# One tick or step of difference: stage schedules of a fused twelve-sublayer decoder on one core

### What is the reference?

```python
x = ln(x + L0_attn(x)); x = ln(x + L0_xattn(x, ctx))
# integer FFN: weights are integers with zero point 128 and one scale a row
W = (wq - 128) * scale[:, None];  x = ln(x + down(silu(gate(x)) * up(x)))        # hidden size 704
x = ln(x + L1_attn(x)); x = ln(x + L1_xattn(x, ctx))
# quantised FFN, hidden size 1024
xn = (x - mean) / sqrt(var + 1e-8);  s = 127 / max|xn|;  xq = clip(round(s * xn), -128, 127) / s
x = ln(x + (silu(xq @ sign(Wg).T) * (xq @ sign(Wu).T)) @ sign(Wd).T)
# cumulative attention (own residual inside), then the decayed recurrence over the 64 tokens of a sequence
x = ln(x + L2_attn(x))
no = max(o, u + k); A = exp(o - no); E = exp(u + k - no);  y = (A * p + E * v) / (A * q + E)
no2 = max(w + o, k); A2 = exp(w + o - no2); E2 = exp(k - no2);  p, q, o = A2 * p + E2 * v, A2 * q + E2, no2
x = ln(x + y)                                                                   # k = x, v = ctx
# fp8 linear, y = bf16(fp8(x / xs) @ fp8(W / ws).T * xs * ws) + bias
x = ln(x + L2_ffn(x))
x = ln(x + L3_attn(x))                                                          # 16 heads of 128, alibi bias
# context attention: 16 query heads, 4 key heads of 128, q and k with RMS norm, additive mask
x = ln(x + L3_xattn(x, ctx))
# bit-linear FFN, hidden size 1024: h = clip(LN(v) * 128 / max|LN(v)|) * max|LN(v)| / 128, weights ternary
x = ln(x + bitlinear(gelu(bitlinear(x, w_fc)), w_proj))
```

### What was edited?

In the integer FFN, the turn of x moves ahead of the down projection in TensorE's step. In the quantised FFN, every piece behind `p0_dve` comes a step later, so a tile is quantised in one step and turned in the next. The same is done in the bit-linear FFN, where the normalising of x also moves from DVE to ACT and POOL makes one more [128, 1] value for it. In the decayed recurrence, `args_dve`, `exp_act`, `stats_dve` and `scale_act` come a tick earlier, and DVE's list is in another order. In the fp8 linear, all pieces come a tick later. In the context attention, the first context tiles are loaded ahead of the biases and of `wo`, and ACT's list has `turn_act` ahead of `square_act`. `SECTIONS` is adapted.

```diff
@@ -769,10 +769,12 @@
         w = self.wd[0:rest, full, :]
         v.scalar_tensor_tensor(w, w.bitcast(I32), -128.0, self.sd[0:rest, :], ALU.add, ALU.mult).then_inc(self.dequantised.sem, 1)
 
-    def p0_pe(self, pe, t, s):
+    def turn_x_pe(self, pe, t, s):
         if first(t):
             self.enter(pe, 0)
         self.head_pe(pe, t, s, self.bT)
+
+    def gates_pe(self, pe, t, s):
         pe.wait_ge(self.xT_ready.sem, self.xT_ready.all(t))
         if first(t):
             pe.wait_ge(self.dequantised.sem, self.dequantised.done)
@@ -823,7 +825,7 @@
 
     def programs(self):
         return {
-            "pe": [(2, self.p2_pe), (0, self.p0_pe)],
+            "pe": [(0, self.turn_x_pe), (2, self.p2_pe), (0, self.gates_pe)],
             "act": [(1, self.p1_act), (0, self.p0_act)],
             "dve": [(3, self.p3_dve), (1, self.p1_dve), (3, self.tail_scale)],
             "pool": [(3, self.tail_pool)],
@@ -1587,10 +1589,10 @@
 
     def programs(self):
         return {
-            "pe": [(2, self.down_pe), (1, self.p1_pe), (2, self.down_project), (0, self.p0_pe)],
-            "act": [(2, self.down_act), (1, self.p1_act), (0, self.p0_act)],
-            "dve": [(3, self.p3_dve), (0, self.in_stats), (1, self.p1_dve), (0, self.p0_dve), (3, self.tail_scale)],
-            "pool": [(3, self.tail_pool), (0, self.in_pool)],
+            "pe": [(3, self.down_pe), (2, self.p1_pe), (3, self.down_project), (1, self.p0_pe)],
+            "act": [(3, self.down_act), (2, self.p1_act), (1, self.p0_act)],
+            "dve": [(4, self.p3_dve), (0, self.in_stats), (2, self.p1_dve), (0, self.p0_dve), (4, self.tail_scale)],
+            "pool": [(4, self.tail_pool), (0, self.in_pool)],
             "sp": [],
         }
 
@@ -1626,8 +1628,12 @@
         self.rs2 = [wk(f"hidden_rstd{s}", [P, 1]) for s in (0, 1)]
         self.hq = wk("hidden_clipped", [P, H])
         self.shift2 = [wk(f"hidden_shift{s}", [P, 1]) for s in (0, 1)]
-        self.clip1, self.clip2 = st("quantised", 7), st("quantised_hidden", 6)
+        self.clip1, self.clip2 = st("quantised", 6), st("quantised_hidden", 6)
         self.h_normed = st("h_normed")
+        self.x_normed = st("exped")
+        self.n_shift_ready = st("maxed")
+        self.xns = [wk(f"x_normed{s}", [P, D]) for s in (0, 1)]
+        self.n_shift = [wk(f"in_shift{s}", [P, 1]) for s in (0, 1)]
         self.h_mv, self.h_factor = st("h_mv_ready"), st("h_factor", 3)
         self.h_sum = st("h_summed", 2)
         self.geluted = self.gated = st("gated", 2)
@@ -1695,10 +1701,25 @@
         def free():
             if begun(t - 2):
                 dve.wait_ge(self.x_turned.sem, self.x_turned.all(t - 2))
-        dve.wait_ge(self.n_rstd_ready.sem, self.n_rstd_ready.all(t))
-        link = Links(dve.wait_ge, self.clip1, t)
-        link(self.nc.vector.tensor_scalar(self.xn[:], self.p.x_all[:, t.index, :], self.n_mv[s][:, 0:1], self.n_rstd[s][:, 0:1], ALU.subtract, ALU.mult))
-        self.clip(link, self.xn[:], self.q1[:], self.xc[s][:], free)
+        dve.wait_ge(self.x_normed.sem, self.x_normed.all(t))
+        self.clip(Links(dve.wait_ge, self.clip1, t), self.xns[s][:], self.q1[:], self.xc[s][:], free)
+
+    def in_pool(self, pool, t, s):
+        pool.wait_ge(self.n_mv_ready.sem, self.n_mv_ready.all(t))
+        pool.tensor_tensor(self.n_ve[s][:], self.n_mv[s][:, 1:2], self.eps[:], ALU.add).then_inc(self.n_ve_ready.sem, 1)
+        pool.wait_ge(self.n_ve_ready.sem, self.n_ve_ready.all(t))
+        if begun(t - 2):
+            pool.wait_ge(self.x_normed.sem, self.x_normed.all(t - 2))
+        pool.tensor_tensor(self.n_rstd[s][:], self.n_ve[s][:], self.p.minus_half[:, 0:1], ALU.pow).then_inc(self.n_rstd_ready.sem, 1)
+        pool.wait_ge(self.n_rstd_ready.sem, self.n_rstd_ready.all(t))
+        pool.tensor_scalar(self.n_shift[s][:], self.n_mv[s][:, 0:1], self.n_rstd[s][:, 0:1], -1.0, ALU.mult, ALU.mult).then_inc(self.n_shift_ready.sem, 1)
+
+    def normx_act(self, act, t, s):
+        act.wait_ge(self.n_shift_ready.sem, self.n_shift_ready.all(t))
+        if begun(t - 2):
+            act.wait_ge(self.clip1.sem, self.clip1.all(t - 2))
+        self.nc.scalar.activation(self.xns[s][:], self.p.x_all[:, t.index, :], ACT.Identity, bias=self.n_shift[s][:, 0:1],
+                                  scale=self.n_rstd[s][:, 0:1]).then_inc(self.x_normed.sem, 1)
 
     def p0_pe(self, pe, t, s):
         pe.wait_ge(self.clip1.sem, self.clip1.all(t))
@@ -1769,10 +1790,10 @@
 
     def programs(self):
         return {
-            "pe": [(4, self.down_pe), (1, self.p1_pe), (4, self.down_project), (0, self.p0_pe)],
-            "act": [(4, self.down_act), (2, self.norm_act), (1, self.p1_act), (0, self.p0_act)],
-            "dve": [(5, self.p4_dve), (0, self.in_stats), (3, self.p2_dve), (0, self.p0_dve), (1, self.p1_dve), (5, self.tail_scale)],
-            "pool": [(5, self.tail_pool), (0, self.in_pool), (1, self.p1_pool)],
+            "pe": [(5, self.down_pe), (2, self.p1_pe), (5, self.down_project), (1, self.p0_pe)],
+            "act": [(5, self.down_act), (3, self.norm_act), (2, self.p1_act), (0, self.normx_act), (1, self.p0_act)],
+            "dve": [(6, self.p4_dve), (0, self.in_stats), (4, self.p2_dve), (0, self.p0_dve), (2, self.p1_dve), (6, self.tail_scale)],
+            "pool": [(6, self.tail_pool), (0, self.in_pool), (2, self.p1_pool)],
             "sp": [],
         }
 
@@ -2203,9 +2224,9 @@
         at = self.FIRST
         return {
             "pe": [(at, self.turn_x_pe), (at + 13, self.turn_y_pe)],
-            "act": [(at, self.turn_x_act), (at + 7, self.exp_act), (at + 15, self.scale_act)],
-            "dve": [(at + 14, self.stats_dve)] + [(at + 5 + i, self.args_dve(i)) for i in range(2)] +
-                   [(at + 8, self.y_dve(0)), (at + 9, self.y_dve(1)), (at + 12, self.y_dve(2))],
+            "act": [(at, self.turn_x_act), (at + 6, self.exp_act), (at + 14, self.scale_act)],
+            "dve": [(at + 12, self.y_dve(2)), (at + 4, self.args_dve(0)), (at + 5, self.args_dve(1)), (at + 13, self.stats_dve),
+                    (at + 8, self.y_dve(0)), (at + 9, self.y_dve(1))],
             "pool": [(at + 8, self.values_pool), (at + 14, self.tail_shift_pool)],
             "sp": [(at, self.load_sp)],
         }
@@ -2218,7 +2239,7 @@
 
     EPS = 1e-6
     TICKS = 12
-    Y, SUM, SCALE = 4, 5, 6
+    Y, SUM, SCALE = 5, 6, 7
     unused = ("x_turned", "xT_ready")
 
     def __init__(self, plan, weights, source):
@@ -2345,9 +2366,9 @@
 
     def programs(self):
         return {
-            "pe": [(self.Y, self.make_y_pe), (0, self.turn_x_pe)],
-            "act": [(self.SCALE, self.scale_act), (self.Y, self.scale_y_act), (1, self.copy_x_act)],
-            "dve": [(self.SUM, self.sum_dve), (0, self.round_x_dve)],
+            "pe": [(self.Y, self.make_y_pe), (1, self.turn_x_pe)],
+            "act": [(self.SCALE, self.scale_act), (self.Y, self.scale_y_act), (2, self.copy_x_act)],
+            "dve": [(self.SUM, self.sum_dve), (1, self.round_x_dve)],
             "pool": [(self.SUM, self.tail_shift_pool)],
             "sp": [],
         }
@@ -2428,7 +2449,7 @@
         B = p.bank
         self.bA, self.bR, self.bS, self.bW, self.bT, self.bY = (B[0], B[1], B[2]), B[3], p.ps[:, 4:6, :], (B[4], B[5]), B[6], B[7]
         self.turns = Turns(p, "turn_bank", self.NT, self.TICKS,
-                           {"x8": 0, "x": self.TURN_X, **{f"probs{k}": self.PROBS[k] for k in (0, 1)}, **{f"y{i}": self.TURN_Y[i] for i in range(4)}})
+                           {"x8": 1, "x": self.TURN_X, **{f"probs{k}": self.PROBS[k] for k in (0, 1)}, **{f"y{i}": self.TURN_Y[i] for i in range(4)}})
         self.x_copied = st("x_copied")
         self.made = st("made", 12)
         self.squared, self.ss_ready = st("squared", self.N), st("ss_ready", self.N)
@@ -2828,11 +2849,6 @@
         return {0: self.emptied.end(end, 5), 1: self.emptied.end(end), 2: self.turned_out.end(end), 3: self.biased.end(end, 1), 4: self.biased.end(end, 1),
                 5: self.y_out.end(end), 6: self.y_out.end(end), 7: self.summed.end(end, 1)}
 
-    def setup_sp(self, sp):
-        for tensor, source in self.late:
-            sp.dma_start(tensor[:], source).then_inc(self.late_in.sem, 16)
-        sp.dma_start(self.wo[:], self.p.ins["L3_xattn_Wo"].rearrange("(h p) n -> p h n", p=P)).then_inc(self.wo_in.sem, 16)
-
     def setup_dve(self, dve):
         dve.wait_ge(self.late_in.sem, self.late_in.done)
         self.nc.vector.tensor_scalar(self.kw[:], self.kraw[:], self.HD ** -0.5, None, ALU.mult).then_inc(self.kw_ready.sem, 1)
@@ -2845,6 +2861,11 @@
             sp.wait_ge(self.made.sem, self.made.at(t - 2, 2))
         sp.dma_start(self.cT[s][:, :, 0:P], self.p.ctxT_tiles[:, t.index, :, :]).then_inc(self.c_loaded.sem(t), 16)
         sp.dma_start(self.cT[s][:, :, P:P + SEQ], self.p.ctxT_tiles[:, t.index, :, 0:SEQ]).then_inc(self.c_loaded.sem(t), 16)
+        if first(t):
+            for tensor, source in self.late:
```

(11 more changed lines are left out.)

### What does the profiler show before the change?

The page is one execution under the profiler, slowest core; times in us unless marked ns, Lnnn a source line. Parts: engine busy times, 40 slices in busy tenths (PEclk is TensorE's granted clock), DMA queues, the critical chain, the costliest instruction groups (busy, mean ns, idle before and its releaser), DMA issues.

```text
span 4795.0 us, 87756 instructions
## 1 busy us (share of the span) xinstructions
PE 4434.6 (92%) x32596; PEld 3115.7 (65%) x32643; DVE 3241.5 (68%) x6057; ACT 2078.8 (43%) x4422; POOL 1522.6 (32%) x3073
## 2 busy tenths in 40 slices
PE   8998998899989988888699999999997999999898
PEld 6776887455546677777366666666664666666666
DVE  5667227788878688888555555555554677666698
ACT  4544113355544333333355555555543444444343
POOL 1111004434412233333344444444432323333222
PEclk9999999899999999999899999999998999999999
DMA  1013003444420200000000000000001000000000
GB/s 45 2 28 91 1 1 71 102 91 91 91 60 1 75 8 8 8 8 8 31 1 1 1 1 1 1 1 1 1 1 57 9 10 8 9 8 7 3 16 18
DMA packets 118790, 117.08 MB, mean 24 GB/s; under 512 B 22688, under 2 KB 110560, under 8 KB 113248
## 3 DMA queue, kind: packets, MB, share of 16 engines
q1 hardware_dynamic: 116656, 108.45, 8.8%
q10 hardware_dynamic: 1712, 3.02, 0.2%
HBM read 93.85 MB, written 16.78 MB: 23 GB/s over the span
## 4 chain that ended last, share of the span: by engine, by line
PE 78%; DVE 14%; issue 4%; ACT 3%; POOL 1%; DMA 1%; SPq 0%; ACTq 0%; POOLq 0%; DVEq 0%
PE banks L2491 14%; PE banks L2888 6%; PE banks L1303 5%; PE banks L2741 5%; PE banks L3105 4%; PE banks L1966 4%; PE banks L789 4%; PE banks L1286 3%; PE banks L1179 2%; PE banks L2005 2%; PE banks L2557 2%; PE banks L818 2%; PE banks L2974 2%; PE banks L3074 1%; PE banks L2657 1%
## 5 line engine op out<-in xcount | busy, mean ns | idle before, releaser
L301 POOL TENSOR_TENSOR var_eps<-mean_var,ln_eps 128x1 f32<-128x1 f32 x384 | 79.3, 206 | 1017.7 <-DVE mean_var L297 938.6
L1343 ACT ACTIVATE exps<-banks 128x512 f32<-128x512 f32 x512 | 284.7, 595 | 218.3 <-PE banks L1286 218.2
L1191 DVE TENSOR_REDUCE neg_max<-banks 128x4 f32<-128x1024 f32 x256 | 309.4, 1210 | 86.3 <-PE banks L1179 86.1
L2512 ACT ACTIVATE squares<-banks 128x512 f32<-128x512 f32 x256 | 152.9, 597 | 440.5 <-PE banks L2491 440.5
L2545 DVE TENSOR_TENSOR q_normed<-banks,factors 128x512 f32<-128x512 f32 x256 | 176.3, 689 | 229.3 <-POOL factors L2535 229.3
L2929 ACT ACTIVATE squares<-q_normed 128x512 f32<-128x512 f32 x160 | 100.8, 630 | 402.6 <-DVE q_normed L2919 402.6
L1966 PE MATMUL banks<-yT,w_swiglu 128*128 128x128 f32 x2048 | 267.8, 291 | 1.5 <-ACT yT L1950 1.3
L2535 POOL TENSOR_TENSOR factors<-mean_squares,minus_half 128x4 f32<-128x4 f32 x256 | 258.5, 1010 | 21.5 <-POOL mean_squares L2531 0.3
L1966 PEld LDWEIGHTS banks<-yT,w_swiglu 128*128 128x128 f32 x2048 | 260.7, 207 | 3.7 <-ACT yT L1950 1.5
L2491 PE MATMUL banks<-wq,x_turned 128*128 128x512 f32 x512 | 248.8, 608 | 3.2 <-ACT x_turned L2471 1.9
L2741 PE MATMUL banks<-w_proj,yT 128*128 128x256 f32 x1024 | 242.2, 380 | 3.4 <-ACT yT L2724 3.3
(11 more groups left out here) (379 smaller groups left out, 11083.2 us busy)
## 6 DMA issues: line engine op xcount, KB each, us to landing
contextT<-in_ctxT SPq DMA_DIRECT2D x96, 128.0 KB, 2.5
parts_context<-parts SPq DMA_DIRECT2D x96, 64.0 KB, 2.5
parts_x<-parts SPq DMA_DIRECT2D x96, 64.0 KB, 2.0
stack<-parts_context SPq DMA_DIRECT2D x32, 192.0 KB
stack<-parts_x SPq DMA_DIRECT2D x32, 192.0 KB
stack<-in_c_fill SPq DMA_DIRECT2D x8, 640.0 KB, 14.8
context<-in_ctx SPq DMA_DIRECT2D x64, 64.0 KB, 2.2
context<-in_ctx SPq DMA_DIRECT2D x32, 128.0 KB, 2.3
```

Of the source, the lines that this page charges most:

```text
L1191: v.tensor_reduce(self.mx[s][:, :, 2 * i:2 * i + 2].rearrange("p h g -> p g h"), self.bM[i % 2].rearrange("p g (h c) -> p g h c", h=DH), A ...
L1343: self.nc.scalar.activation(self.e[n % 8][:], self.bE[self.slot(t, n) % 2].rearrange("p (l c) -> p l c", l=DH), ACT.Exp, scale=self.TOK ** ...
```

### What were the times without the change?

| what | value |
|---|---|
| time, median of 3 runs | 4793.36 us (4789.65 to 4793.59) |
| profiled execution, its own time | 4796.86 us |
| its span | 4795.0 us |
| mean granted TensorE clock | 0.972 of full speed |
| busy: PE, PEld, DVE, ACT, POOL | 92%, 65%, 68%, 43%, 32% |
| integer FFN, 430 to 721 us: PE, DVE, ACT busy | 269.67, 94.00, 53.29 us of 291 |
| quantised FFN, 1400 to 1635 us | 213.22, 180.17, 96.75 us of 235 |
| cumulative and decayed, 1660 to 2225 us | 497.30, 459.59, 206.79 us of 565, granted clock 0.94 |
| fp8 and alibi, 2333 to 3578 us | 1210.23, 713.86, 636.87 us of 1245 |
| context attention, 3640 to 4450 us | 784.42, 556.82, 332.89 us of 810 |
| bit-linear FFN, 4525 to 4770 us | 225.78, 227.18, 108.03 us of 245 |

### Faster or slower?

Change in run time: -3.2%.

| what | before | after |
|---|---|---|
| time, median of 4 runs | 4791.81 us (4789.65 to 4793.59) | 4637.52 us (4635.82 to 4642.01) |
| ratio of the times, 95% interval | | 0.9678 (0.9663 to 0.9694) |
| profiled execution, its own time | 4796.86 us | 4635.98 us |
| its span | 4795.0 us | 4634.2 us |
| mean granted TensorE clock | 0.972 | 0.981 |

The kernel became 3.2% faster, 154 us. I forecast 4678 us, a gain of 115, and a range that ended at 4645; so it ended outside on the fast side.

The account below looks back on a forecast made before the run. The prediction took TensorE to bound nearly every section touched, with DVE becoming the bound in the bit-linear FFN. Gains of 14 + 17 + 30 + 22 + 13 + 25 = 121 us, discounted to 115, gave 4678 us, 80% range 4645 to 4718.

Parts of the forecast that it names:

- decayed recurrence: TensorE's 71.9 us wait for ACT's scaling, now between both exponential groups, shrinks; DVE's later denominator gives half or more back: 25 us.
- the case for a slower kernel: Decayed section: DVE's chain starts some 1.3 us later over 32 tiles, twice, costing 85 us; other gains 70; 4808 us; chance 0.02.
- The push that the prediction looked for: Decayed recurrence: the cumulative stage's exponentials come later, so DVE starts its denominator later, giving back half or more of 71.9 us.
- Integer FFN: x turned ahead of the down projection hides ACT's copy; the wait of 14.3 us goes whole, counted as 14.
- Quantised FFN: x_int made a step ahead removes 19.9 us of waits; DVE, busy 180 of 235 us, leaves room; counted 17.
- Fp8: The turn waited 1.1 us a tile for the shared turn bank, free a tick later; 30 of 32.6 us counted.
- Context attention: Key and query copies ahead of squares: 16 of 21.5 us; first context tile ahead of late weights: about 6 more.
- Bit-linear FFN: TensorE's 25.4 us wait for x_clipped; DVE becomes the bound, so only normalisation moved to ACT counts, 0.41 us a step: 13.
- small new waits: Across the changed sections, a discount on the summed gains, from 121 to 115 us.

### Why was the prediction too cautious?

**The main cause.** Of the 154 us, 49 came from the decayed recurrence: with its order put back alone the kernel took 4685.44 us instead of 4637.52, and with it alone changed 4741.41 instead of 4790.02 (the kernel before, in the same round). I had counted 25. About half of the 49 us is TensorE's clock. With 16 idle-filling transposes a tile as the only change to the old kernel, the granted clock in that section went from 0.94 to 0.99 and the time fell by 26 us, though ACT's scaling and DVE's denominator came no earlier in the tile. The Trainium skill, TensorE: Matmul & The Clock Gate, section "Part 1: The HAM clock gate", says that the clock has two levels, set by how busy the engine has been of late; the trace agrees, with 2.32 us of idle time ahead of windows granted 0.76 and 0.67, and 1.00 when most of that time was filled.

**The step that failed.** The prediction priced the decayed recurrence by waits alone: of the 71.9 us that TensorE waited for ACT's scaling, half or more would be given back, so 25 us. The lower clock behind each of these waits stood in the sum at nothing, without a reason, though the case for a slower kernel counted a slower clock as a cost. The runs showed 26 us in its place, by the kernel with the waits filled. The waits themselves fell about as counted. In the section, those for the turn of x went from 66.3 to 1.9 us, those for the gate products rose from 0.2 to 28.9 and those for y from 9.8 to 23.0, which leaves 22.5. Two of these rows as they were before (total us, times, longest):

```profile
PE banks L2101 <- issue: 66.3, 29, 2.3
PE banks L1943 <- DVE y L1926: 9.8, 5, 2.7
```

**A second step failed, without cost.** The prediction said that ACT's cumulative exponentials would now come later, that DVE would therefore start its denominator later, and that this would give half or more of the 71.9 us wait back. About two thirds did come back, but not in this way; that the amount was met is luck. Timeline of the kernel after:

```profile
1864.40 0.38 ACT L1999 ACTIVATE tanh<-banks 128x256 f32<-128x256 f32 x1 [2.28 <-PE banks L1987]
...
1865.41 2.02 PE L1987 MATMUL banks<-yT,w_swiglu 128*128 128x128 f32 x16 [1.05 <-DVE hidden L2011]
...
1866.54 0.56 ACT L325 ACTIVATE x_all<-banks,shift,rstd 128x256 f32<-128x256 f32 x1
...
1866.99 0.47 ACT L1923 ACTIVATE weighted_and_weights<-banks,rq_rk 128x256 f32<-128x256 f32 x1
1867.27 0.38 PE L2122 MATMUL banks<-ident,x_all 128*128 128x128 f32 x2
...
1867.50 0.48 DVE L1932 SCALAR_TENSOR_TENSOR weighted_and_weights<-banks,rx,weighted_and_weights 128x256 f32<-128x256 f32 x1 [1.44 <-ACT weighted_and_weights L1923]
...
1867.90 0.74 DVE L2186 TENSOR_TENSOR_SCAN denominator<-decay,key_weight 128x260 f32<-128x260 f32 x1
...
1868.68 0.43 DVE L2187 TENSOR_TENSOR a_q<-now_weights,denominator 128x256 f32<-128x256 f32 x1
1869.14 0.42 DVE L2188 TENSOR_TENSOR den<-a_q,now_weights 128x256 f32<-128x256 f32 x1
...
1875.20 0.42 DVE L1947 TENSOR_TENSOR y<-banks,rden 128x256 f32<-128x256 f32 x1
```

The same operations before:

```profile
1905.49 0.38 ACT L1978 ACTIVATE tanh<-banks 128x256 f32<-128x256 f32 x1 [2.28 <-PE banks L1966]
...
1909.09 1.13 POOL L2155 TENSOR_TENSOR weighted<-key_weight,values 128x256 f32<-128x256 f32 x1 [2.35 <-ACT now_weights L2147]
...
1909.78 0.73 DVE L2166 TENSOR_TENSOR a_q<-now_weights,denominator 128x256 f32<-128x256 f32 x1
...
1910.54 0.83 DVE L2167 TENSOR_TENSOR den<-a_q,now_weights 128x256 f32<-128x256 f32 x1
...
1917.01 0.42 DVE L1926 TENSOR_TENSOR y<-banks,rden 128x256 f32<-128x256 f32 x1
```

Take the tanh of the second gate as zero. The denominator's scan starts 3.50 us behind it after (1867.90 less 1864.40) and 3.55 before (1909.04 less 1905.49). It isn't later. The cumulative exponentials are (1866.99 less 1864.40 is 2.59 us, where it was 0.73), but the decayed ones, which moved a tick earlier, now run ahead of them, and DVE waits for only the first of the three cumulative activations, not for all three. That one ends 0.04 us before DVE goes on. From the scan to y takes 7.30 us instead of 7.97, because two DVE operations take 0.43 and 0.42 us instead of 0.73 and 0.83. POOL's products of weights and values ran beside them before and now run ahead of them. The Trainium skill, GPSIMD Engine Reference, section "1. Specifications", says that GpSimd shares its way to SBUF with VectorE, with contention where DVE reads two SBUF inputs; these two operations do, and the trace agrees.

The push that the prediction looked for exists, but it is hidden. In the kernel after with the scaling alone put back to its old tick, the scan started 3.05 us behind the tanh, so the scaling in between costs 0.45 us. But there it ran beside one of POOL's products and took 1.20 us instead of 0.74:

```profile
1867.02 1.20 DVE L2186 TENSOR_TENSOR_SCAN denominator<-decay,key_weight 128x260 f32<-128x260 f32 x1
```

So y came 10.81 us behind the tanh there and comes 10.80 us behind it after; before, it was 11.52.

What gave back was another thing. DVE's second arguments and statistics now stand ahead of its gate products, and PE waits 1.05 us for them in the row above (28.9 us in all), and 23.0 us in all for y.

How the 49 us split is best known for the clock. By the medians, filling the waits gave 26 us, and the scaling put back alone cost 9 (4646.47 us), which leaves 14 for the earlier arguments, exponentials and statistics; each of these carries 8 us of uncertainty or more, by the intervals of the ratios. Single traces say otherwise of the last two. First to last, the gate matmuls of the section spread over 620.4 us before, 592.7 with the waits filled, 581.8 with the scaling put back and 569.1 after: 28, 11 and 13 us. And a steady tile with a full clock took 18.67, 18.52 and 17.9 us in the last three, which makes the scaling's place worth more than the earlier arguments, exponentials and statistics. No run changed the arguments, exponentials and statistics by themselves.

**Integer FFN: counted 14 us for x turned ahead of the down projection, 20.9 came.** The mechanism was right and the term too small, since the listed wait isn't the whole price of one. Timeline of PE before, then after:

```profile
475.83 0.38 PE L276 MATMUL banks<-ident,x_all 128*128 128x128 f32 x2
476.67 1.16 PE L789 MATMUL banks<-xT,w_gate 128*128 128x128 f32 x8 [0.46 <-ACT xT L284]
477.67 1.06 PE L789 MATMUL banks<-xT,w_up 128*128 128x128 f32 x8
```

```profile
480.67 0.38 PE L276 MATMUL banks<-ident,x_all 128*128 128x128 f32 x2
480.89 2.75 PE L820 MATMUL banks<-w_down,hidden 128*128 128x256 f32 x12
483.48 1.05 PE L791 MATMUL banks<-xT,w_gate 128*128 128x128 f32 x8
```

From the turn's start to the next matmul went 0.84 us with the wait and 0.22 without, a difference of 0.62 for a listed 0.46. By these rows, in which the ends of matmuls are modelled, neighbours overlap by 0.16 us, and a wait takes that away too. 20.9 us over 31 steps are 0.67 each.

**Quantised FFN: counted 17 for x quantised a step ahead, 21.3 came,** for the same reason: the step went from 6.85 to 6.17 us where the listed wait was 0.51. The position attention ahead of it gave 3.9 us back: DVE's ternary weights are now made a step earlier, and PE waits 21.7 us for neg_max_parts where it waited 7.2, while an 8.5 us wait ahead of the first x_int is gone. That the one wait grew because the other went is read from the order of the work; no run tried it.

**Fp8: counted 30, 35.8 came.** A tick later the turn finds the shared bank free, as forecast. Its wait of 32.6 us is gone whole, and PE was busy for 1208.44 of 1210 us from 2240 to 3450 us. Where the other 3 us come from no run shows.

**Context attention: counted 22, 18.4 came, but not as said.** Loading the first context tile ahead of the late weights gave 12.0 us instead of 6: PE waits 2.1 us for that tile instead of 13.9. Putting ACT's key and query copies ahead of its squares gave 6.4 at most instead of 16. PE's waits for these copies fell from 21.5 to 13.0 us, but those for the normed queries rose from 4.0 to 10.7. What is left of the wait for the copies is the one below in both kernels (this is after): two turns follow each other through one bank, and the copy between them starts at once in either order.

```profile
3858.02 0.60 PE L2995 MATMUL banks<-ident,q_normed 128*128 128x128 f32 x4
...
3858.66 0.69 ACT L3007 ACTIVATE qT<-banks,q_weight 128x512 f32<-128x512 f32 x1 [0.96 <-PE banks L2995]
...
3859.49 0.63 PE L2995 MATMUL banks<-ident,q_normed 128*128 128x128 f32 x4 [0.43 <-ACT qT L3007]
```

**Bit-linear FFN: counted 13 for the normalisation moved from DVE to ACT, 16.5 came.** The mechanism was right and the size near: DVE is the bound, and the step went from 8.95 to 8.50 us, the 0.41 us operation and its 0.04 us of handing on. The waits for x_clipped gave way to 10.0 us of waits for DVE's other product.

So the other parts were forecast at 96 us and gave 113 by the marks, or 109 with what the position attention gave back. (The marks are those of the two profiled executions, which lie 161 us apart, the medians 154.) The forecast had also taken 6 us off its sum of 121 for small new waits, of which the 3.9 us of the position attention is one. The forecast range would have held the time had the decayed recurrence alone come as counted.

### What carries over to other kernels?

Follow a chain through the semaphores' counts, not through the list of pieces: a consumer may need only the first of the operations that you moved. When you price a wait of TensorE, add what the overlap of matmuls and the granted clock behind the wait lose. A sum over waits alone missed 26 of 49 us here. Look at the clock in windows of a few us around each repeated wait, as a mean over the section hides it. To learn what the clock alone costs, fill the wait with idle work and change nothing else.

### What did the runs show of the hardware?

- An idle stretch of 2.32 us a tile was followed by slower gate matmuls in 22 of 28 tiles, at a granted clock of 0.94 over the section. Filled with transposes, the same schedule ran at 0.99 and took 26 us less. In the new kernel with ACT's scaling alone put back to its old tick, PE waited 1.59 us ahead of the turn and 0.50 us ahead of a gate in the tile looked at, and the clock was 1.00 from 1700 to 2150 us.
- A wait of TensorE of 0.46 us, for ACT's copy between two dependent matmuls, cost 0.62 to 0.67 us.
- A DVE operation with two SBUF inputs of 256 f32 a partition took 0.42 us alone and 0.73 to 0.83 us beside POOL's products of the same size. A scan begun 0.08 us behind such a product took 1.20 us instead of 0.74; one begun 0.05 us ahead of it took 0.70, and the product 1.13 us instead of 0.68.
